# A state-space scan: the decay exponents' row term broadcast by DMA instead of built by small matmuls

### What does this kernel compute?

```python
proj = jnp.einsum('bld,pd->blp', hidden_states, in_proj_w)      # 4096 -> gate 4096, hbc 6144, dt 64
xBC = jax.nn.silu(conv(hbc))                                    # causal, 4 taps
dt_p = jax.nn.softplus(dt + dt_bias)
A = -jnp.exp(A_log)
dA = jnp.exp(dt_p * A)
def step(state, inp):
    dA_t, dtx_t, B_t, C_t = inp
    state = state * dA_t[..., None, None] + dtx_t[..., None] * B_t[:, :, None, :]
    return (state, jnp.einsum('bhpn,bhn->bhp', state, C_t))
```

### What does the change do?

L itself is computed and stored negated. Before the first unit, -L with heads as partitions goes to memory (lt_sp, head-major, 128 tokens a row) and -L with tokens as partitions becomes a fifth table (tab_sp). For each unit a DMA reads 8 heads by 128 tokens, 4 KB, into all 128 partitions (lt, 512 KB written). VectorE takes the maximum of it with the partition's own value of -L, per head (step M, 1.5 mm steps ahead of A). ScalarE then computes exp(-1 * that + bias) with the partition's -L of that head (a column of the fifth table, loaded once a group) as bias, which is exp(min(L_i, L_j) - L_j), head by head: eight activations of 128x128 in place of two of 128x512. The 16 small matmuls, the two bounds by zero and the split of L in two bfloat16 halves are gone.

```diff
+    def nls_col(g, c, j):
+
+        return f32v(O_LS[g % 2] + (c * 8 + j) * 4, 1)
+
+    def nls_rep(g, c):
+        return f32ap(O_LS[g % 2] + c * 32, [[1, 8], [0, 128]])
...
-        steps += [(t, 1, ("A", u)), (t + 1, 1, ("B", u)), (t + 2, 1, ("C", u)), (t + 4, 1, ("X", u)),
+        steps += [(t - 1.5, 1, ("M", u)), (t, 1, ("A", u)), (t + 1, 1, ("B", u)), (t + 2, 1, ("C", u)), (t + 4, 1, ("X", u)),
...
+        steps.append((t - 7 if u else t_tab + 26, 1, ("lt", u)))
...
-                for q, t in enumerate((t_dtp, t_eL, t_eS, t_s1)):
+                for q, t in enumerate((t_dtp, t_eL, t_eS, t_s1, t_x)):
                     e.dma_start(rows(tab_sp, 8 * GW, q * 128, 128, 0, 8 * GW), t).then_inc(d_tst, 16)
+            elif kind == "F":
+                k, = n
+                e.wait_ge(v_ltm, k + 1)
+                if k == 2:
+                    e.wait_ge(d_zero, 16)
+                e.dma_start(bass.AP(lt_sp, k * 4 * 8192, [[128, 64], [8192, 4], [1, 128]]),
+                            lt_st[k]).then_inc(d_ltm, 16)
+            elif kind == "lt":
+                u, = n
+                g, c = u // NCH, u % NCH
+                if u == 0:
+                    e.wait_ge(d_ltm, 16 * (NCH // 4))
+                if u >= 2:
+                    e.wait_ge(AA.sem, AA.at(u - 2, "e1"))
+                e.dma_start(lt[u % 2], bass.AP(lt_sp, c * 8192 + g * 1024, [[0, 128], [1, 1024]])).then_inc(
+                    d_lt[u % 2], 16)
...
+                e.dma_start(f32v(O_LS[g % 2], GW), rows(tab_sp, 8 * GW, 4 * 128, 128, g * GW, GW)).then_inc(
+                    d_ls[g % 2], 16)
...
-                         start=True, stop=True).then_inc(PA.sem, 1)
-                for jb in range(2):
-                    if u > 0:
-                        e.wait_ge(VA.sem, VA.at(u - 1, f"min{jb}"))
-                    for j4 in range(4):
-                        h = g * 8 + jb * 4 + j4
-                        o = (PSC, PSD)[jb][0:128, j4 * 128:(j4 + 1) * 128]
-                        e.matmul(o, head_col(O_ID2, h), hl(c), start=True, stop=False)
-                        mm = e.matmul(o, hl(c), head_col(O_NID2, h), start=False, stop=True)
-                    mm.then_inc(PA.sem, 1)
+                         start=True, stop=True).then_inc(p_tr, 1)
...
-                    e.wait_ge(VA.sem, VA.at(u, f"min{jb}"))
+                    e.wait_ge(v_max, u + 1)
                     if u > 0:
                         e.wait_ge(VA.sem, VA.at(u - 1, f"scm{jb}"))
-                    e.activation(m_w[jb], dm_w[jb], AF.Exp).then_inc(AA.sem, 1)
+                    for j in range(4 * jb, 4 * jb + 4):
+                        i = e.activation(m_w[jb][:, j % 4 * 128:(j % 4 + 1) * 128], lt[u % 2][:, j * 128:(j + 1) * 128],
+                                         AF.Exp, scale=-1.0, bias=nls_col(g, c, j))
+                    i.then_inc(AA.sem, 1)
...
-                v_seq.inc(e.tensor_copy(bfv(O_HL + k * 1024, 512), PSF[:, 0:512]))
-                e.wait_ge(v_seq.sem, v_seq.n)
-                e.tensor_tensor(bfv(O_HL + k * 1024, 512, 64, 64), PSF[64:128, 0:512],
-                                bfv(O_HL + k * 1024, 512, 64, 64), ALU.subtract).then_inc(v_hl, 1)
+                if k == 2:
+                    e.wait_ge(d_zero, 16)
+                e.tensor_scalar(lt_st[k], PSF[0:64, 0:512], -1.0, None, ALU.mult).then_inc(v_ltm, 1)
...
-            elif kind == "A":
-                u, = n
-                if u == 0:
-                    e.wait_ge(d_tst, 64)
-                for jb in range(2):
-                    e.wait_ge(PA.sem, PA.at(u, f"m{jb}"))
-                    if u > 0:
-                        e.wait_ge(AA.sem, AA.at(u - 1, f"e{jb}"))
-                    e.tensor_scalar(dm_w[jb], (PSC, PSD)[jb][:, 0:512], 0.0, None, ALU.min).then_inc(VA.sem, 1)
+            elif kind == "M":
+                u, = n
+                g, c = u // NCH, u % NCH
+                if c == 0:
+                    e.wait_ge(d_ls[g % 2], 16 * (g // 2 + 1))
+                e.wait_ge(d_lt[u % 2], 16 * (u // 2 + 1))
+                e.tensor_tensor(lt[u % 2], lt[u % 2], nls_rep(g, c), ALU.max).then_inc(v_max, 1)
```

More of the change, by code:

```diff
@@ L16 @@
 O_PH = 147456
-O_HL = O_PH
+O_LT = (O_PH, O_PH + 39552)
 O_TAB = O_PH + 4096
@@ L27 @@
 O_YXD = O_PH + 35456
-O_DM = O_PH + 39552
 O_MW = O_PH + 43648
@@ L34 @@
 O_STM = O_PH + 56448
+O_LS = (O_PH + 58880 + 528, O_PH + 64704)
 O_C = O_PH + 58880
@@ L96, in build_mamba @@
     hbc_sp = dint("hbc_sp", CONV, HP, BF16)
-    tab_sp = dint("tab_sp", 4 * 128, 8 * GW, F32)
+    tab_sp = dint("tab_sp", 5 * 128, 8 * GW, F32)
+    lt_sp = dint("lt_sp", NCH * 64, 128, F32)
     gate_sp = dint("gate_sp", II, L, BF16)
@@ L140, in build_mamba @@
     epsc = f32v(O_C + 2400, 1)
-    O_ID2, O_NID2 = O_C + 2432, O_C + 2560
     cw_s = f32v(O_C + 2688, 192)
@@ L144, in build_mamba @@
     nw_s = f32v(O_C + 3648, 32)
-    O_NEGA, O_DTB, O_DREP = O_STM, O_STM + 256, O_C + 3776
-    O_XDT = O_C + 4032
+    O_NEGA, O_DTB, O_DREP = O_STM, O_STM + 256, O_C + 2432
+    O_XDT = O_C + 3776
     crow = [f32v(O_XBC + 28672 + 256 * i, n, 0, 1) for i, n in enumerate((64, 64, 64, 4))]
@@ L164, in build_mamba @@
     O_A2 = O_T[7] + 4096
-    t_a2 = f32v(O_A2, 512)
+    t_a2 = f32v(O_A2, 256)
+    lt_st = [f32v((O_LT[0], O_HBC)[k // 2] + k % 2 * 2048, 512, 0, 64) for k in range(4)]
     zero = bfv(O_HBC, 192)
@@ L202, in build_mamba @@
     yxd = [f32v(O_YXD + 2048 * i, 512) for i in range(2)]
-    dm_w = [f32v(O_DM + 2048 * i, 512) for i in range(2)]
+    lt = [f32v(o, 1024) for o in O_LT]
     m_w = [bfv(O_MW + 1024 * i, 512) for i in range(2)]
@@ L261, in build_mamba @@
     d_tab = [sem(f"d_tab{i}") for i in range(2)]
+    d_ls = [sem(f"d_ls{i}") for i in range(2)]
     d_hb = [sem(f"d_hb{i}") for i in range(2)]
@@ L284, in build_mamba @@
     AB = Steps(sem("a_tab"), "abs exp ln eL eS ed")
-    p_tab, p_lfm, v_hl, v_a2 = sem("p_tab"), sem("p_lfm"), sem("v_hl"), sem("v_a2")
+    p_tab, p_lfm, v_ltm, v_a2 = sem("p_tab"), sem("p_lfm"), sem("v_ltm"), sem("v_a2")
+    d_ltm, v_max = sem("d_ltm"), sem("v_max")
+    d_lt = [sem(f"d_lt{i}") for i in range(2)]
     a_tap, v_conv, a_conv = sem("a_tap"), sem("v_conv"), sem("a_conv")
-    PA = Steps(sem("p_a"), "tr m0 m1")
-    VA = Steps(sem("v_a"), "min0 min1 scg scm0 scm1")
+    p_tr = sem("p_tr")
+    VA = Steps(sem("v_a"), "scg scm0 scm1")
     AA = Steps(sem("a_a"), "xtm e0 e1")
@@ L523, in sync_prog @@
                 if g == 0:
-                    e.wait_ge(d_tst, 64)
+                    e.wait_ge(d_tst, 80)
                 elif g >= 2:
@@ L530, in sync_prog @@
                                 d_tab[g % 2], 16)
+                if g == 0:
+                    e.wait_ge(v_cst, 7)
+                elif g >= 2:
+                    e.wait_ge(AA.sem, AA.at((g - 1) * NCH - 1, "e1"))
+                e.dma_start(f32v(O_LS[g % 2], GW), rows(tab_sp, 8 * GW, 4 * 128, 128, g * GW, GW)).then_inc(
+                    d_ls[g % 2], 16)
             elif kind == "hb":
@@ L641, in pe_prog @@
             e.wait_ge(d_row[i], 16)
-            e.wait_ge(v_cst, 7 + i)
+            e.wait_ge(v_cst, 3 + i)
             n = csrc[i][1]
             e.matmul(PSG[0:128, 0:n], onesrow, crow[i], start=True, stop=True).then_inc(p_cst, 1)
-        e.wait_ge(v_cst, 11)
+        e.wait_ge(v_cst, 7)
         e.wait_ge(d_wdt, 16)
@@ L684, in pe_prog @@
                 for q in range(4):
-                    mm = e.matmul(PSF[0:128, q * 128:(q + 1) * 128], t_a2[:, q * 128:(q + 1) * 128], triu,
+                    mm = e.matmul(PSF[0:64, q * 128:(q + 1) * 128], t_a2[:, q * 64:(q + 1) * 64], triu,
                                   start=True, stop=True)
@@ L692, in pe_prog @@
                 if u == 0:
-                    e.wait_ge(v_hl, NCH // 4)
+                    e.wait_ge(v_ltm, NCH // 4)
                     e.wait_ge(VB.sem, VB.at(0, "S"))
@@ L847, in act_prog @@
                     e.wait_ge(GA.sem, GA.at(u - 2, "dtxs"))
-                e.wait_ge(PA.sem, PA.at(u, "tr"))
+                e.wait_ge(p_tr, u + 1)
                 e.copy(xbtm[r], PB[:, 0:640]).then_inc(AA.sem, 1)
@@ L924, in dve_prog @@
         e.tensor_copy(id128b, cst[:, 128:256]).then_inc(v_cst, 1)
[L925 to L928, removed]
         e.tensor_copy(selTb, selTf).then_inc(v_cst, 1)
@@ L968, in dve_prog @@
                 e.wait_ge(v_seq.sem, v_seq.n)
+                v_seq.inc(e.tensor_scalar(t_x, t_L, -1.0, None, ALU.mult))
+                e.wait_ge(v_seq.sem, v_seq.n)
                 e.tensor_tensor(t_S, t_S, t_L, ALU.subtract).then_inc(VB.sem, 1)
@@ L977, in dve_prog @@
                 else:
-                    e.wait_ge(v_hl, k)
-                v_seq.inc(e.tensor_copy(f32ap(O_A2, [[128, 4], [8, 8], [1, 8]]),
-                                        f32ap(O_T[4] + k * 128, [[8, 4], [GW, 8], [1, 8]])))
-                e.wait_ge(v_seq.sem, v_seq.n)
-                e.tensor_copy(f32ap(O_A2 + 256, [[128, 4], [8, 8], [1, 8]]),
```

(2 more changed lines are left out.)

### What did one profiled run look like?

The page is one execution under the profiler, slowest core; times in us unless marked ns, Lnnn a source line. Parts: engine busy times, 40 slices in busy tenths (PEclk is TensorE's granted clock), DMA queues, the critical chain, the costliest instruction groups (busy, mean ns, idle before and its releaser), DMA issues.

```text
span 4570.3 us, 72344 instructions; the slowest of 8 cores (4550.9 to 4570.3 us)
## 1 busy us (share of the span) xinstructions
PE 4359.3 (95%) x22962; PEld 2062.7 (45%) x23412; DVE 2321.9 (51%) x3493; ACT 1464.1 (32%) x2589; POOL 1695.7 (37%) x1617
## 2 busy tenths in 40 slices
PE   4899999999999999999999779999999999999996
PEld 2444544444544454454445324444444444444442
DVE  0147676676766767676676244433332333233344
ACT  0025555545455554555544221112111111110000
POOL 6014434343443433434334311113443344324455
PEclk9999999999999999999999889999999999999998
DMA  9645556555556555555533898867886676569885
GB/s 123 109 94 109 109 94 111 110 99 104 109 97 111 101 104 112 104 103 109 108 68 67 188 151 196 199 172 225 237 237 182 205 232 222 191 204 276 286 268 191
DMA packets 410047, 698.68 MB, mean 153 GB/s; under 512 B 121512, under 2 KB 256808, under 8 KB 379560
## 3 DMA queue, kind: packets, MB, share of 16 engines
q1 hardware_dynamic: 296680, 399.30, 32.6%
q0 software_dynamic: 48480, 177.26, 24.9%
q10 hardware_dynamic: 64512, 117.47, 7.2%
HBM read 667.66 MB, written 245.42 MB: 200 GB/s over the span
## 4 chain that ended last, share of the span: by engine, by line
PE 49%; DVE 16%; ACT 15%; issue 9%; DMA 4%; POOL 4%; SPq 2%; DVEq 1%; ACTq 1%; another core or an unknown queue 0%; POOLq 0%
PE PS L750 35%; PE PS L660 11%; DVE AR L1003 9%; ACT L865 3%; POOL AR L1241 3%; ACT L840 3%; ACT AR L800 2%; ACT AR L863 2%; DVE AR L1046 2%; DVE AR L1043 2%; SPq L497 2%; DVE AR L1034 1%; ACT AR L849 1%; DMA AR<-xt 1%; ACT AR L840 1%
## 5 line engine op out<-in xcount | busy, mean ns | idle before, releaser
L660 PE MATMUL PS<-AR 128*128 128x512 bf16 x9960 | 2214.0, 380 | 79.8 <-DMA AR<-xt 65.0
L750 PE MATMUL PS<-AR 128*128 128x512 bf16 x8022 | 1800.5, 381 | 70.2 <-DVE AR L1069 42.1
L660 PEld LDWEIGHTS PS<-AR 128*128 128x128 bf16 x10240 | 998.2, 98 | 1236.9 <-issue 86.7
L750 PEld LDWEIGHTS PS<-AR 128*128 128x128 bf16 x8192 | 792.0, 98 | 1043.3 <-issue 118.2
L1003 DVE SCALAR_TENSOR_TENSOR AR<-AR 128x256 f32<-128x256 bf16 x1152 | 714.8, 627 | 179.6 <-ACT AR L800 95.9
L1269 POOL TENSOR_TENSOR AR<-AR 128x512 f32<-128x512 f32 x248 | 362.8, 1463 | 1138.0 <-ACT AR L900 1138.0
L1100 DVE TENSOR_TENSOR AR<-PS,AR 128x512 f32<-128x512 f32 x256 | 177.0, 691 | 1048.5 <-PE PS L750 1035.6
L900 ACT ACTIVATE AR<-AR 128x512 f32<-128x512 f32 x256 | 161.3, 630 | 1237.9 <-DVE AR L1100 1237.7
L1241 POOL TENSOR_TENSOR AR<-AR 128x512 f32<-128x512 f32 x128 | 162.1, 1266 | 834.5 <-DVE AR L1046 834.5
L941 DVE CAST AR<-PS 128x512 bf16<-128x512 f32 x320 | 218.1, 682 | 280.3 <-PE PS L660 280.2
L1212 POOL TENSOR_TENSOR AR<-AR 128x512 bf16<-128x512 bf16 x128 | 133.3, 1041 | 511.2 <-ACT AR L849 511.2
(11 more groups left out here) (121 smaller groups left out, 2932.9 us busy)
## 6 DMA issues: line engine op xcount, KB each, us to landing
AR<-win_t POOLq DMA_DIRECT2D x80, 1024.0 KB, 8.5
AR<-wu_bf SPq DMA_DIRECT2D x75, 1024.0 KB, 7.1
AR<-wo_bf SPq DMA_DIRECT2D x64, 1024.0 KB, 7.5
wo_bf<-wout_t POOLq DMA_DIRECT2D x32, 1024.0 KB, 16.2
wu_bf<-wup_t POOLq DMA_DIRECT2D x32, 1024.0 KB, 15.9
AR<-xt SPq DMA_DIRECT2D x128, 256.0 KB, 7.2
r_sp<-AR ACTq DMA_DIRECT2D x128, 256.0 KB, 7.0
AR<-r_sp SPq DMA_DIRECT2D x128, 256.0 KB, 7.3
```

What stands on the lines that cost most here:

```text
L660: mm = e.matmul(ps[0:128, 0:TT], wtile(i)[:, dc * 128:(dc + 1) * 128], xsl(it, dc), start=(dc == 0), stop=(dc == 31))
L750: mm = e.matmul(ps[0:128, 0:TT], w2(tile_of[G], dc), ysl(tt, dc), start=(dc == 0 and mat == 0), stop=(dc == 31))
```

### What were the times without the change?

| | |
|---|---|
| median of 3 runs | 4632.35 us (4566.68 to 5432.74) |
| profiled execution, its own time | 4571.81 us |
| its span (slowest core, core 2) | 4570.3 us |
| all cores | 4550.9 to 4570.3 us |
| PE busy | 4359.3 us (95%) |
| DVE busy | 2321.9 us (51%) |
| ACT busy | 1464.1 us (32%) |
| POOL busy | 1695.7 us (37%) |
| 1000 to 1400 us: PE, DVE, ACT, POOL busy | 396.00, 277.22, 204.66, 159.73 us |
| 1000 to 1400 us: granted PE clock, DMA share, GB/s | 1.00, 0.57, 105 |

### Faster or slower?

Change in run time: +1.9%.

The changed kernel took 4,656.28 us in its fastest run, against 4,566.68 us before. The ratio of undisturbed runs is 1.0189 (95% interval 1.0172 to 1.0206), so it is slower by 1.9%; whether by more than 2% the interval leaves open. (The medians of all runs, 4,822.19 and 4,605.27 us, also hold runs in which one die ran at a lower clock; the ratio leaves those out.)

The account below looks back on a forecast made before the run. The prediction took the ring of waits through VectorE, GpSimd and ScalarE, not TensorE, to bound the scan stage. To 4,570 us before it added 85 us (0.65 us net a unit, 128 times): 4,655 us, between 4,565 and 4,760.

Parts of the forecast that it names:

- its one term of 85 us: Scan stage: longer exponentials add 0.65 us net a unit, 128 times, 85 us more in all.
- TensorE was said not to pace the scan stage: Scan stage, about 300 to 2,400 us: the chain of waits avoids TensorE; rival that TensorE paces: about 4,460 us, no own chance.
- The 115 us of matmul time: Sixteen small matmuls hold TensorE about 0.9 us a unit, about 115 us for 128 units; said to turn into idle time.
- The exponentials were said to add 1.5 us a unit to ScalarE: ScalarE in the scan: eight of 128 columns with bias take 2.7 us together, two of 512 took 1.15.
- Part was said to come back from the convolution: VectorE in the scan: masks hide some; the convolution, slowed to 3.03 us beside GpSimd, would start as GpSimd ends.
- The maximum was said to fit in VectorE's idle gap: VectorE ahead of the transposes' copy: maximum over 1,024 columns takes about the 1.3 us a unit of the bound it replaces.
- The broadcasts were said to have 10 us and never to be waited for: Scan's DMA: 512 KB a unit on queues 55% busy have about 10 us to land and should not be waited for.

### Why the prediction had the time but not its parts

The main cause of the loss is that eight exponentials of 128 columns, each with a bias column, stand in place of two of 512 columns without: put alone into the kernel before, this made the scan stage 50 us longer (1.0104 of before, 1.0059 to 1.0149). The second is that broadcasts landed too late for VectorE, which cost the slowest core 36 us; with each broadcast issued six steps earlier (a step is 8 matmuls, about 1.95 us) this was gone. Together they are the 86 us by which the stage of the slowest core grew; its span was 4,658.9 us, and that of the slowest core before 4,570.3 us. That the forecast of 4,655 us came within 2 us of the measured 4,656.28 is luck: its one term of 85 us was too large, and a second one was missing.

- **TensorE was said not to pace the scan stage, though 99% busy: shown.** The chain of waits ran through VectorE, GpSimd and ScalarE, in whose loop of 17.06 us a unit no wait ends with TensorE. With the small matmuls still in place, the longer exponentials alone made this loop 0.41 us longer, so TensorE did not set its length. With the small matmuls left out and both losses taken away (broadcasts issued earlier, two exponentials of 512 columns), the kernel took 1.0004 of before (0.9989 to 1.0019), and TensorE was busy for 383.57 us of 400 instead of 396.00. The 115 us of matmul time turned into idle time: what the gaps between the starts of TensorE's matmuls hold above the usual 0.22 us, from 300 to 2,500 us on core 0, grew from 14 to 123 us.
- **The exponentials were said to add 1.5 us a unit to ScalarE, 0.65 us net to the loop, 85 us in all: right mechanism, wrong size.** (128 times 0.65 are 83 us.) Eight took 2.44 us against 1.15 for two, 1.29 us more, and the loop grew by 0.41 us, 52 us in 127 periods. Each takes 390 ns, but the next starts some 293 ns after it ((2.44 - 0.39) / 7); 0.33 us was estimated, between an activation of one column with a bias (294 ns) and one of 256 columns that has none (411 ns). The Trainium skill, "ScalarE: Activation LUTs", section "What ACT_TABLE_LOAD costs", gives 280 ns plus 0.833 ns a column for an activation with a bias per partition, and an overlap of 93 ns between two: by that page, an estimate of 387 ns each and 2.44 us for eight. The trace agrees, with 390 ns and 2.44 us. Much of the extra time seems to be the bias column: one column without a bias took 203 ns before, 91 ns less than with one. That makes, as an estimate, 0.7 us in eight, of the 1.29 us; no run shows it.

```profile
L867 ACT ACTIVATE AR<-AR 128x1 f32<-128x1 f32 x104 | 21.1, 203 | 9.5
```

- **Part was said to come back from the convolution: shown, and it was the larger part.** The convolution behind the masks started 4.3 us after the start of the copy instead of 3.3, 1.0 us later, but three operations of the convolution took 2.43 us instead of 3.03, as one of them ran beside GpSimd instead of two. Of 1.29 us, 0.41 stayed. The Trainium skill, "SBUF — State Buffer", section "Who interferes with whom", states that a VectorE instruction with two SBUF inputs contends with a GpSimd instruction that reads SBUF. The trace agrees: an operation of the convolution took 0.49 us alone and 1.27 us beside GpSimd's addition.
- **The maximum was said to fit in VectorE's idle gap: right, though it takes longer.** It took 1.77 us in the mean instead of 1.3. With the broadcasts in time the stage took 2,248.6 us in the mean of the cores; with the eight exponentials alone in the kernel before, without any maximum, it took 2,251.4.
- **The broadcasts were said to have 10 us and never to be waited for: wrong.** This is the step that failed. The mean DMA share of 55% said nothing about the moment of issue. A broadcast issued within 4 us behind GpSimd's pair of weight DMAs took 12 to 21 us to land, 13 to 17 times a core, and one issued 4 to 7 us behind took 11 to 20 us, six times a core, where the median was 6.5 us on the slowest core. VectorE waited 49 to 116 us a core. About the first 50 us of these waits fell in the gap that VectorE has anyway: the core with 49.2 us of waits had a stage only 50 us longer than before, which the exponentials explain alone. Beyond it, waits of 115.5 us cost 36 us. With the broadcast issued 13 steps ahead instead of 7, the waits were gone on seven cores and 0.6 us on the eighth, and the stage was 2,247.6 to 2,250.6 us.

The Trainium skill, "DMA: Bandwidth & Descriptors", section "Queues, rings and completion order", states that each DMA engine takes turns between the queues that have work for it, a packet at a time. The trace agrees. The broadcast that took 21.1 us was issued on SyncE's queue 0.4 us behind a 128 KB store. From 576.3 us on, the store's 1 KB packets start in turns with GpSimd's, which have 8 KB (about 1 us each) and then 32 KB (up to 4.7 us each). The first packet of the broadcast itself started 16.2 us after its issue, 1.7 us ahead of the end of GpSimd's last. All 23 broadcasts of this core that took 12 us or more began so late: their first packets started 8 to 16 us after the issue, against 1.6 us (median) where the landing took less than 8 us.

### What carries over to other kernels?

Busy share doesn't name the pacing engine: look whether the chain of waits through a stage ever passes the engine from which work is taken away, and price the change on the loop that it does pass. A small load is as late as the large ones issued just ahead of it, so give it lead for the worst landing, not for the median or the mean DMA share. Splitting one activation in four short ones pays the part that does not depend on the columns four times: with a bias column, 128 columns took 390 ns here and one column still 294.

### What was not expected of the hardware?

- Landing time of one and the same 512 KB load varied from 4.0 to 21.1 us on one core (3.9 to 25.1 us when issued earlier), and waits for it differed between cores from 49 to 116 us, so the cores' spans spread from 19 us to 51 us apart.
- The maximum and GpSimd's cast of the state got in each other's way: the cast had a median of 609 ns before and of 1,602 ns after, and the maximum took 2.05 us in the unit shown above, but 1.23 us in the one with the late broadcast, where GpSimd stood still. It is off the loop, and the stages above show no cost of it.
- After the 6.5 us in which TensorE idled, its granted clock was at the lower of its two levels, 1.2 GHz (0.50 in the stretch of 595 to 598 us), and back at full by 602 us:

```profile
595.00:598.00 3.00, 2.69 (x7) 1.02 (x8) 1.22 (x4) 3.00 (x10) 0.00 (x0) 0.50 0.53 152
598.00:602.00 4.00, 4.00 (x24) 1.88 (x22) 3.42 (x7) 2.54 (x4) 0.00 (x0) 0.81 0.16 52
602.00:610.00 8.00, 8.00 (x43) 3.77 (x41) 5.90 (x8) 3.62 (x9) 1.73 (x2) 1.00 0.09 33
```
